# Two of the three small operations that make the maxima's parts on GpSimd, and their turning in front of the output

**Profiler page.** The page is one execution under the profiler, slowest core; times in us unless marked ns, Lnnn a source line. Parts: engine busy times, 40 slices in busy tenths (PEclk is TensorE's granted clock), DMA queues, the critical chain, the costliest instruction groups (busy, mean ns, idle before and its releaser), DMA issues.

```text
span 3177.4 us, 70528 instructions
## 1 busy us (share of the span) xinstructions
PE 3042.6 (96%) x30408; PEld 1482.9 (47%) x30408; DVE 2297.7 (72%) x2683; ACT 1395.4 (44%) x1497; POOL 488.0 (15%) x221
## 2 busy tenths in 40 slices
PE   7999998999999999999999999999999999999998
PEld 4444445554444444555444444455534444445553
DVE  5777777787677777678667777768866777776867
ACT  3333333556433333356643333335563333334565
POOL 1000003450000000245000000125401000013540
PEclk9999999999999999999999999999999999999999
DMA  3000100211210101020121010102112010100001
GB/s 118 19 26 22 26 23 21 57 27 39 63 39 22 26 22 26 16 60 23 42 72 26 22 26 22 29 14 61 28 36 79 22 26 22 26 22 20 22 16 38
DMA packets 178444, 107.12 MB, mean 34 GB/s; under 512 B 81501, under 2 KB 147165, under 8 KB 178137
## 3 DMA queue, kind: packets, MB, share of 16 engines
q1 hardware_dynamic: 178136, 102.60, 12.3%
HBM read 93.12 MB, written 9.42 MB: 32 GB/s over the span
## 4 chain that ended last, share of the span: by engine, by line
PE 80%; DVE 11%; issue 3%; ACT 3%; DMA 3%; SPq 0%; POOL 0%; DVEq 0%; ACTq 0%
PE scores L709 18%; PE o_acc L721 17%; PE work L748 12%; PE work L742 12%; PE work L793 10%; PE work L668 5%; DVE acc L904 3%; DVE tile_max L883 3%; PE work L780 3%; ACT probs L829 1%; DVE o_sum L910 1%; PE work L774 1%; PE scores L702 1%; PE work L784 1%; DMA recip<-rows_dram 1%
## 5 line engine op out<-in xcount | busy, mean ns | idle before, releaser
L829 ACT ACTIVATE probs<-scores 128x1024 f32<-128x1024 f32 (+1 forms) x744 | 934.3, 1290 | 449.7 <-PE scores L709 434.4
L883 DVE TENSOR_REDUCE tile_max<-work 128x2 f32<-128x1024 f32 x500 | 611.4, 1223 | 436.1 <-PE work L668 436.1
L904 DVE TENSOR_TENSOR acc<-acc,probs 128x1024 f32<-128x1024 f32 (+1 forms) x544 | 857.9, 1577 | 31.2 <-ACT probs L829 6.9
L721 PE MATMUL o_acc<-probs,v_tok 128*64 128x512 f32 (+1 forms) x4096 | 769.4, 605 | 0.2 <-ACT probs L825 0.2
L1028 POOL TENSOR_TENSOR inv<-sumsq,power 128x16 f32<-128x16 f32 x64 | 186.2, 2909 | 1956.0 <-DVE sumsq L966 1956.0
L793 PE MATMUL work<-wo,o_sum 128*32 128x512 f32 (+1 forms) x2072 | 399.4, 600 | 59.5 <-issue 27.8
L709 PE MATMUL scores<-q_high,k_high 64*128 64x512 f32 (+1 forms) x1952 | 370.0, 492 | 0.8 <-ACT probs L829 0.8
L721 PEld LDWEIGHTS o_acc<-probs,v_tok 128*64 128x64 f32 (+1 forms) x4096 | 164.5, 122 | 324.7 <-issue 315.5
L988 DVE TENSOR_TENSOR resid<-work,resid 128x512 f32<-128x512 f32 x384 | 261.5, 685 | 70.0 <-PE work L793 69.9
L668 PE MATMUL work<-k_high,q_high 64*128 64x512 f32 x1000 | 267.6, 532 | 31.5 <-DVE tile_max L883 22.2
L709 PE MATMUL scores<-q_low,k_high 64*128 64x512 f32 (+1 forms) x1952 | 296.9, 392 | 0.0
(11 more groups left out here) (89 smaller groups left out, 2565.4 us busy)
## 6 DMA issues: line engine op xcount, KB each, us to landing
recip<-rows_dram SPq DMA_DIRECT2D x380, 64.0 KB, 2.2
stage<-in_x_dram SPq DMA_DIRECT2D x8, 1024.0 KB, 7.1
wq<-in_L_xattn_Wq_dram SPq DMA_DIRECT2D x32, 256.0 KB, 2.9
resid<-in_x_dram SPq DMA_DIRECT2D x8, 1024.0 KB, 5.2
wo<-in_L_xattn_Wo_dram SPq DMA_DIRECT2D x32, 256.0 KB, 2.8
out_dram<-resid SPq DMA_DIRECT2D x7, 1024.0 KB, 4.3
wk<-in_L_xattn_Wk_dram SPq DMA_DIRECT2D x32, 192.0 KB, 2.5
wv<-in_L_xattn_Wv_dram SPq DMA_DIRECT2D x32, 192.0 KB, 2.6
```

The source lines that it names most:

```text
L721: mm = pe.matmul(o_acc[h * d:(h + 1) * d, :], v_tok[par][:, kt, h * d:(h + 1) * d], probs[:, unit_slot(t, n, kt, h // 2), h % 2, :], start ...
L829: act.activation(block_probs(t, n, kt), scores[:, 2 * (no % 2):2 * (no % 2) + g, :], ACT.Exp, scale=(1.0, float(D1) ** 0.5 / QK_SCALE ** 2 ...
L883: dve.tensor_reduce(tile_max[:, qt, :, n:n + 1], maxima_banks(e), AX.X, ALU.max, negate=True).then_inc(dve_freed, 1)
L904: dve.tensor_tensor(a, block_probs(t, n, 0) if kt == 1 else a, block_probs(t, n, kt), ALU.add).then_inc(add_ok, units)
```

**Old kernel.**

- time, median of 3 runs: 3179.01 us (3171.63 to 3180.96)
- the profiled execution: 3179.22 us, span 3177.4 us
- PE busy: 3042.6 us (96%)
- DVE busy: 2297.7 us (72%)
- ACT busy: 1395.4 us (44%)
- POOL busy: 488.0 us (15%)
- granted TensorE clock, mean: 0.996
- chain that ended last: PE 80%, DVE 11%, issue 3%, ACT 3%, DMA 3%

**Reference program.**

```python
def layer0(x, context, Wq, Wk, Wv, Wo, bo, gamma, beta):     # heads of 64
    h = _layernorm(x, gamma, beta)
    Q, K, V = heads(h @ Wq), heads(context @ Wk), heads(context @ Wv)
    attn = jnp.einsum('bihd,bjhd->bhij', Q, K)
    attn = jax.nn.softmax(attn, axis=-1) * scale
    vals = jnp.einsum('bhij,bjhd->bihd', attn, V)
    return x + vals @ Wo + bo
def layer1(x, encoder_out, norm_w, wq, wkv, wout):           # heads of 32
    xn = x * jax.lax.rsqrt(jnp.mean(x * x, axis=-1, keepdims=True) + EPS_RMS) * norm_w
    q, k, v = heads(xn @ wq), *heads(encoder_out @ wkv)
    q, k = unit(_rotate(q, cos, sin)), unit(_rotate(k, cos, sin))
    logits = jnp.einsum('bqhd,bkhd->bhqk', q, k) * sqrt(HEAD_DIM)
    return x + (softmax(logits) @ v) @ wout
```

**Modification.** The copy and the subtraction that make the two bf16 parts of the maxima go from VectorE to GpSimd; the reduction that joins the maxima stays on VectorE and writes one of two buffers `neg`. GpSimd now walks the plan in VectorE's order, so that its two operations stand where VectorE's stood. In the third step the turning (`T`, or `qT` in the last half) comes in front of the outputs instead of behind them, except in the half where the outputs are those of turn 7, half 0.

```diff
@@ -197,13 +197,13 @@
     half[1].early += E("recip", t, n)
     half[2].early += E("norm_o", t, n)
     if l == 1:
-        beside[2][:0] = outs[0:2]
+        beside[2][1:1] = outs[0:2]
         beside[3][:0] = outs[2:4] + E("swap", b + 1, 1)
     elif (p, n) == (7, 0):
         beside[2][:0] = outs[0:2]
         beside[3][:0] = outs[2:4]
     else:
-        beside[2][:0] = outs[0:1]
+        beside[2][1:1] = outs[0:1]
         beside[3][:0] = outs[1:2]
...
-        neg = sb("neg", [P, HT, G0])
+        neg = [sb(f"neg{i}", [P, HT, G0]) for i in range(2)]
...
@@ -877,18 +878,16 @@
         def _(dve):
             def rowmax(e):
                 half, n, qt = e.i
-                if (n, qt) == (0, 0) and (e.t, half) != (0, 0):
-                    dve.wait_ge(neg_max_ok, max_no(e.t, half) - 1)
+                no = max_no(e.t, half)
+                if (n, qt) == (0, 0) and no > 1:
+                    dve.wait_ge(neg_ok, no - 1)
                 dve.wait_ge(work_full, e.full)
                 dve.tensor_reduce(tile_max[:, qt, :, n:n + 1], maxima_banks(e), AX.X, ALU.max, negate=True).then_inc(dve_freed, 1)
                 if (n, qt) == (1, HT - 1):
                     dve.wait_ge(dve_freed, e.dve)
-                    no = 2 * max_no(e.t, half)
-                    dve.tensor_reduce(neg[:, :, :], tile_max[:, :, :, :], AX.X, ALU.min).then_inc(neg_step, 1)
-                    dve.wait_ge(neg_step, no - 1)
-                    dve.tensor_copy(neg_max[:, :, 0:D0 + 1:D0], neg[:, :, :]).then_inc(neg_step, 1)
-                    dve.wait_ge(neg_step, no)
-                    dve.tensor_tensor(neg_max[:, :, 1:D0 + 2:D0], neg[:, :, :], neg_max[:, :, 0:D0 + 1:D0], ALU.subtract).then_inc(neg_max_ok, 1)
+                    if no > 2:
+                        dve.wait_ge(neg_max_ok, no - 2)
+                    dve.tensor_reduce(neg[no % 2][:, :, :], tile_max[:, :, :, :], AX.X, ALU.min).then_inc(neg_ok, 1)
 
             def added(t, n, kt):
                 if kt == 0 or kt > last_sum(t):
@@ -1021,6 +1020,17 @@
 
         @block.gpsimd
         def _(pool):
+            def rowmax(e):
+
+                half, n, qt = e.i
+                if (n, qt) != (1, HT - 1):
+                    return
+                no = max_no(e.t, half)
+                pool.wait_ge(neg_ok, no)
+                pool.tensor_copy(neg_max[:, :, 0:D0 + 1:D0], neg[no % 2][:, :, :]).then_inc(neg_step, 1)
+                pool.wait_ge(neg_step, no)
+                pool.tensor_tensor(neg_max[:, :, 1:D0 + 2:D0], neg[no % 2][:, :, :], neg_max[:, :, 0:D0 + 1:D0], ALU.subtract).then_inc(neg_max_ok, 1)
+
             def finish_rotation(e):
                 which, no, ts = "kq".index(e.kind[0]), e.rope, tiles_of(e.i)
                 vec = raw[which][:, ts, :, :]
@@ -1054,7 +1064,8 @@
 
             pool.memset(power[:, :], -0.5).then_inc(power_ok, 1)
             pool.wait_ge(power_ok, 1)
-            run(lambda e: None, lambda t, n, kt: None, lambda t, n, kt: None, entry)
+            pool.wait_ge(consts_ok, 1)
+            run(rowmax, lambda t, n, kt: None, lambda t, n, kt: None, entry, on_vector)
 
 
 # ---- launch: one core; inputs and outputs as the reference has them ----
```

More of the change, by code:

```diff
@@ L483, in build @@
         high_ok = sem("high_ok")
+        neg_ok = sem("neg_ok")
         neg_step = sem("neg_step")
```

**Estimate beforehand.** TensorE, busy for 96% of the span, was taken to bound the kernel, so only its gaps could be won. 3179 - 16 (gaps closed) + 10 (parts queued behind the rotation) = 3173 us, range 3161 to 3184.

**After the run.** About level: a run takes 0.36% less time than it did.

The median went from 3179.07 us (10 runs, 3171.16 to 3182.83) to 3165.97 us (10 runs, 3160.67 to 3169.18): ratio 0.9964, 95% interval 0.9953 to 0.9974, 0.36% faster. The profiled execution has a span of 3166.3 us against 3177.4 us, 11.1 us less.

The account below looks back on a forecast made before the run.

Parts of the forecast that it names:

- the three cases: Whole kernel's time: faster by over 0.3% with chance 0.38, within 0.3% with 0.45, slower with 0.17.
- Main cause of the gain: Third step, first layer: with two small operations off VectorE the row maximum ends some 0.32 us earlier; TensorE's gap just closes.
- The size of that gap: TensorE idle 0.34 us after the attention products; 12 such gaps with 4.0 us in 100 to 540 us, about 16 in four batches.
- The queue on GpSimd: Half beside the rotation of k: parts queue behind it, turning begins 2.5 us late; four times that, 10 us back.
- The turning's place alone is neutral: Third step: turning in front takes 0.4 us, but the residual add waits for the sum's end anyway; no gain or loss.
- The strongest way to a slower kernel: GpSimd slows VectorE beside it and keeps the gaps open; the 10 us loss stands alone with some more, 3190 us.

**Why the prediction was right, and which terms were off.**

The forecast was 3173 us in a range of 3161 to 3184 us; 3165.97 us was measured, from 3179.07 us before. The likeliest of the three cases was given as "within 0.3%", with 0.45; what came was the second, faster by over 0.3%, with 0.36%. The mechanisms of gain and loss were both as forecast. Both were set too small, and that the total came out near is in part luck: the two misses have opposite signs.

- **Main cause of the gain, as forecast: with two small operations less ahead of it on VectorE, a row maximum ends before TensorE needs its banks.** With them on GpSimd the maximum of the third step ended 1.78 us behind the start of the attention products instead of 2.23 us, and TensorE's 0.34 us of idle time behind these products went. With the move to GpSimd alone the kernel took 3162.23 us, against 3173.58 us of the kernel before in the same series (ratio 0.9962; the whole change has 0.9964). With the turning in front alone it took 3169.52 us (0.9990), and the idle time stayed.
- **The size of that gap was set too small.** The prediction took the idle time, 4.0 us in 12 halves of a batch, 16 us in four, and had the maximum end 0.32 us earlier. Measured was 0.46 us in a plain half (one of the 48 halves of the first layer that neither stand beside the rotation of k nor border on the second layer), by the distance from one reduction that joins the maxima to the next; that is 22.8 us in 48, of which some 0.8 us is a single long half in the trace before. Two things make the difference. The next operation on VectorE, the subtraction that makes `q_low`, came 0.44 us closer to the maximum ahead of it (1.34 us from start to start instead of 1.78). Also, TensorE's idle time doesn't show all of a wait: without a wait the next matmuls start while the last ones drain (324.02, where attention ends at 324.13), so from start to start 1.83 us pass in place of 2.27 us, a difference of 0.44 us.
- **The queue on GpSimd was right as a mechanism, and set too low.** The forecast was 2.5 us in one half of each batch, 10 us, as the parts stand behind the rotation of k. Measured were 3.25, 5.00, 4.84 and 5.85 us, 18.9 us. With these four on VectorE again the kernel took 3147.31 us (ratio 0.9915), 0.49% less by the ratios, and the four steps shrank to 1.2 us in all. Two things were missed. The copy takes 1.21 us there in place of 0.22 us, since it runs beside the sum on VectorE and ends with it (1265.42 and 1265.34). And in the last three of the four places TensorE had a lower clock right behind the wait (granted 0.53 from 1266.5 to 1270.0, 0.57 from 2048.0 to 2052.0, 0.50 from 2831.0 to 2836.8 us). The first place had the full clock behind the wait and cost 3.25 us; what the others cost beyond that, 1.6 to 2.6 us each and 5.9 us in all, is an estimate of the clock's share.
- **"The turning's place alone is neutral" missed one place.** In a plain half it is: with it alone each was 0.03 us shorter. But in the first half of a later batch two outputs stood in front of the turning, and it had to wait for the residual add to free its bank, 1.1 us three times. In front it doesn't: 3.9 us were won there with the turning in front alone, 4.7 us in the whole change. Since it also lets TensorE meet the late parts 0.9 us sooner beside the rotation, the order as a whole gained nothing that the times show.
- **The strongest way to a slower kernel, GpSimd beside VectorE keeping the gaps open at 3190 us, did not come true** in the plain halves: there the two operations take 0.22 and 0.23 us and end before the sum starts.

The sum of the forecast's terms was -6 us, that of the measured ones -22.8 - 4.7 + 18.9 = -8.6 us. The rest of the 11 us (by the traces and by the ratio) to 13 us (by the two medians) lies in the program's start, the second layer and its borders. There the traces of the four changed kernels (the whole change, each of its parts alone, and the one with four halves on VectorE) differ among themselves by 5 us, and no cause was found.

**What to carry to other kernels.**

Before a small operation is moved to an engine with spare time, look at what stands in that engine's queue at each place where the operation is needed. Here 60 of 64 places had room, and the 4 that hadn't cost 18.9 us where 27.5 us were gained elsewhere; with these 4 left on VectorE the ratio to the kernel before went from 0.9964 to 0.9915. Price a wait of TensorE from the start of one matmul group to the start of the next, not by its idle time. And when a change has two parts, one trace of each kernel with an anchor, an instruction that stands once in every repeated stage (here the reduction that joins the maxima), tells which part pays, to some hundredths of a microsecond in most stages, far below what the whole time can tell.

**What the runs showed of the hardware.**

- **Small work on GpSimd gets slow beside VectorE's sums.** A copy of 128x8 took 0.22 us in the usual step, where VectorE ran a subtraction with one of its two inputs in PSUM (the banks that TensorE writes), and 1.21 us beside a sum of two tensors in SBUF. That pair of sums took 3.20 us beside the rotation on GpSimd and 2.54 us in the usual step. In the last turn of the second layer of three batches, where the sums are twice as wide, the copy took up to 2.246 us and the subtraction up to 2.359 us; no wait of TensorE was put down to these three. The Trainium skill, "GPSIMD Engine Reference", section "1. Specifications", says that GpSimd's interfaces to SBUF are shared with VectorE, with contention when an instruction of VectorE has two inputs in SBUF; the traces agree.
- **GpSimd keeps its order.** The copy had its input at 1260.49 us and started at 1264.21, when the rotation was done. The Trainium skill, "TensorE: Matmul & The Clock Gate", section "Architectural detail: the array is 16× 32×32, not 1× 128×128", calls the queue of each of GpSimd's cores strictly first in, first out; the trace agrees.
- **TensorE's clock falls for short times, and not always where one expects it.** Windows of before, after and the kernel with the turning in front alone (us, then busy us of PE, PEld, DVE, ACT and POOL, then the mean granted clock and the DMA share):

```profile
core 0: us, PE busy (x) PEld busy (x) DVE busy (x) ACT busy (x) POOL busy (x), PEclk, DMA share, GB/s
1260.00:1280.00 20.00, 16.41 (x156) 9.36 (x152) 16.63 (x25) 6.29 (x8) 12.73 (x6) 1.00 0.14 37
```

```profile
1260.00:1280.00 20.00, 14.72 (x102) 7.80 (x102) 12.98 (x16) 3.74 (x5) 11.66 (x8) 0.84 0.04 11
```

```profile
1260.00:1280.00 20.00, 16.41 (x148) 9.10 (x144) 15.35 (x24) 5.93 (x8) 11.57 (x6) 0.91 0.12 37
```

In the kernel before TensorE was idle for 3.6 us of these 20 and kept 1.00. The kernel after is 5.3 us further in its work at the same time; over the same work, from 1265.5 to 1285.5 us, the kernel before kept 1.00 too. After, TensorE had waited 3.17 us for the parts, and the mean fell to 0.84, a mixture of the two levels 1.2 and 2.4 GHz: the output took 1.38 us there instead of 1.03. A second fall, 0.50 from 1277.0 to 1280.3 us, is in this mean too. But with the turning in front alone, where no such wait is, it fell to 0.91 as well, with the same 16.41 us of busy time as before, and the half took 1.35 us longer. The longest wait ahead of that fall, 1.8 us for a row maximum, stands in the kernel before as well.

Over all runs the mean granted clock was 0.991 to 0.994 with the whole change (10 runs), 0.994 to 0.995 with the move to GpSimd alone (5 runs), 0.994 to 0.997 with the turning in front alone (10 runs), 0.995 to 0.997 with the whole change but the rotation's half on VectorE (4 runs), and 0.994 to 0.997 in the kernel before (14 runs). The kernel in which TensorE waits longest for the parts has the lowest clock. Yet the wait is not all of it: in the first and the last batch the clock fell in the attention products, ahead of the wait, and with the turning in front alone it fell three times without one. What sets a fall off here is left open; it was not tried. Where it isn't hidden by a wait it adds some 1.4 to 2.6 us, several times what a plain half gains.
